# Pair 1 split by graph at the start of an eight-layer graph network kernel, with all five instruction orders planned anew

### What is the reference?

```python
h = jnp.maximum(_layernorm(x, axis=-1), 0.0)
x = x + _L0_gnn_ref(h, adj, ...)      # layers 0, 1
h = jnp.maximum(_layernorm(x, axis=-1), 0.0)
x = x + _L1_gnn_ref(h, adj, ...)      # layer 2
...
# one layer of L0
u = jnp.einsum('bid,bjd->bij', h, h) / temper
a = jax.nn.softmax(u, axis=-1)
delta = a * adjacency_matrix
attn = delta / (jnp.sum(delta, axis=-1, keepdims=True) + 1e-10)
hl, hs, hr = h @ wl.T + b_l, h @ ws.T + b_s, h @ wr.T + b_r
ctx = (einsum(attn * upper, hl) + diag_a[..., None] * hs
       + einsum(attn * lower, hr))
```

### What was edited?

In layer 0 the rows of pair 1 come in two loads, and the norm, the transpose, its parts, the scores and the first projection of that pair are steps of one graph each. The rows of all four graphs stand ahead of the first weight in the load queue. All five lists are ordered anew, with other banks for TensorE's steps, and some steps that either VectorE or GpSimd (or ScalarE) can do change engines. VectorE clears a part of every PSUM bank at the start, and TensorE waits for that. Around nine tenths of the diff are the lists; their first lines are:

```diff
     "sync": (
-        "ldx.0.1 ldx/0.0.0 lda.0.1 ldx/1.0.0 ldt.0.3 ldw.0.0 lda.0.2 ldx.0.2 ldw.1.0 ldt.0.1 ldb.0.0 lda.0.0 ldw.2.0 "
-        "ldr.0.0 ldw.3.0 ldt.0.0 ldx.0.3 ldr.1.0 ldw.4.0 ldw.5.0 lda.0.3 ldt.0.2 tr02.2.0 tr00.2.0 tr10.2.0 tr11.2.0 "
-        "tr12.2.0 tr01.2.0 tr02.2.1 tr00.2.1 tr10.2.1 tr01.2.1 tr12.2.1 tr11.2.1 tr02.2.2 tr01.2.2 tr00.2.2 tr10.2.2 "
...
+        "ldx/0.0.0 ldx/0.0.1 ldx/1.0.1 ldx/1.0.0 ldw.0.0 lda.0.1 lda.0.2 ldb.0.0 ldx.0.2 ldw.2.0 ldw.1.0 lda.0.0 ldr.0.0 "
+        "ldx.0.3 ldt.0.2 ldw.3.0 ldw.5.0 ldt.0.1 ldw.4.0 lda.0.3 ldt.0.0 ldt.0.3 ldr.1.0 tr00.2.0 tr11.2.0 tr10.2.0 "
+        "tr02.2.0 tr12.2.0 tr01.2.0 tr10.2.1 tr02.2.1 tr00.2.1 tr12.2.1 tr01.2.1 tr11.2.1 tr02.2.2 tr00.2.2 tr01.2.2 "
...
     "tensor": (
-        "T/0.0.0@01 T/1.0.0@01 T.0.1@23 u/0.0.0@4 hl/0.0.0@56 u.0.1@2 u/1.0.0@4 hl/1.0.0@56 hl.0.1@01 hr.0.0@34 T.0.2@01 "
...
-        "hr.1.3@01 hs.1.3@23 sc0.2.0@4567 T.2.1@01 sc1.2.0@4567 k.2.1@01 cx.1.3@45 q.2.1@23 v.2.0@01 T.2.2@45 v.2.1@23 "
-        "sc1.2.1@0145 q.2.2@67 sc0.2.1@0145 pv1.2.0@6 pv0.2.0@7 k.2.2@01 T.2.3@23 v.2.2@67 q.2.3@12 sc0.2.2@0345 T.3.0@67 "
...
+        "T/0.0.0@01 T/0.0.1@23 T/1.0.1@23 u/0.0.0@4 T/1.0.0@01 hl/0.0.0@56 u/0.0.1@2 u/1.0.1@2 u/1.0.0@4 hl/0.0.1@01 "
+        "hl/1.0.0@56 hl/1.0.1@01 hr.0.0@34 A.0.0@2 T.0.2@01 A.0.1@5 hr.0.1@67 hs.0.0@34 u.0.2@2 hs.0.1@01 cx.0.0@34 "
...
+        "T.2.0@67 hl.1.3@01 k.2.0@67 q.2.0@01 A.1.3@5 hr.1.3@67 hs.1.3@45 sc0.2.0@0167 T.2.1@23 sc1.2.0@0167 k.2.1@23 "
+        "q.2.1@45 cx.1.3@01 v.2.0@23 T.2.2@45 v.2.1@67 sc1.2.1@0145 q.2.2@23 sc0.2.1@0145 pv1.2.0@2 pv0.2.0@3 k.2.2@01 "
...
     "scalar": (
-        "ln.0.1 ln/0.0.0 ln/1.0.0 Th/0.0.0 wh.0.0 Th/1.0.0 Th.0.1 wh.1.0 un.0.1 un.0.0 ue.0.0 ue.0.1 wh.2.0 rs.0.0 ln.0.2 "
...
+        "ln/0.0.0 ln/0.0.1 Th/0.0.0 ln/1.0.1 wh.0.0 ln/1.0.0 Th/1.0.0 Th/0.0.1 Th/1.0.1 wh.2.0 wh.1.0 un.0.0 ue.0.0 "
...
     "vector": (
-        "x0.0.1 xa.0.1 xv.0.1 x0/0.0.0 xa/0.0.0 xs.0.1 xv/0.0.0 x0/1.0.0 xa/1.0.0 xv/1.0.0 xs/0.0.0 xs/1.0.0 Tl/0.0.0 "
-        "sb1.2.2 sb1.2.1 wl.0.0 Tl/1.0.0 Tl.0.1 x0.0.2 be.0.0 xa.0.2 as.3.1 xv.0.2 um.0.1 um.0.0 wl.1.0 sm1.0.0 sm1.0.1 "
...
+        "x0/0.0.0 xa/0.0.0 xv/0.0.0 x0/0.0.1 xa/0.0.1 xv/0.0.1 xs/0.0.0 x0/1.0.1 xa/1.0.1 xv/1.0.1 xs/0.0.1 x0/1.0.0 "
+        "xa/1.0.0 xv/1.0.0 Tl/0.0.0 xs/1.0.0 xs/1.0.1 wl.0.0 sb1.2.2 sb1.2.1 be.0.0 Tl/1.0.0 Tl/0.0.1 Tl/1.0.1 x0.0.2 "
...
     "gpsimd": (
-        "xp.0.1 xp/0.0.0 xp/1.0.0 xp.0.2 hll.0.1 hrl.0.0 xp.0.3 xs.0.3 am.0.0 am.0.1 hrl.0.1 cp.0.0 hll.0.2 cp.0.1 "
...
+        "xp/0.0.0 xp/0.0.1 xp/1.0.1 xp/1.0.0 xp.0.2 hll.0.1 hll.0.0 xv.0.3 am.0.0 xp.0.3 xs.0.3 am.0.1 cp.0.0 hll.0.2 "
...
+            nc.vector.memset(psum[:, :, BANK - P // 2:BANK], 0.0).then_inc(psum_cleared, 1)
...
             pe.wait_ge(ident_ready, 1)
+            pe.wait_ge(psum_cleared, 1)
```

### What does the profiler show before the change?

How to read it: one execution, slowest core, us unless ns; L and a number is a source line. 1 busy time by engine, 2 the same in 40 slices (tenths; PEclk the granted TensorE clock), 3 DMA queues, 4 the chain that set the end, 5 groups by cost and what they waited for, 6 DMA issues and landing times.

```text
span 359.7 us, 9314 instructions; the slowest of 8 cores (354.9 to 359.7 us)
## 1 busy us (share of the span) xinstructions
PE 325.7 (91%) x3584; PEld 242.6 (67%) x3584; DVE 309.8 (86%) x1008; ACT 243.5 (68%) x531; POOL 204.7 (57%) x206
## 2 busy tenths in 40 slices
PE   0999999999999798299999999999999898979696
PEld 0766677676577576178778888788878685857454
DVE  3799989998989999579897967755789999999995
ACT  3683876664465877489999653656546698999950
POOL 4029436376738995347666435314354667797770
PEclk9999999999999899679999999999999999999999
DMA  7994216101400036909687420010000009186994
GB/s 181 300 318 130 67 67 194 70 3 22 132 3 0 3 59 122 196 22 138 94 126 156 89 66 2 2 46 1 2 2 0 2 5 139 39 120 99 163 153 176
DMA packets 57645, 31.55 MB, mean 88 GB/s; under 512 B 51712, under 2 KB 54272, under 8 KB 57600
## 3 DMA queue, kind: packets, MB, share of 16 engines
q1 hardware_dynamic: 55152, 21.91, 32.1%
q10 hardware_dynamic: 2448, 9.05, 9.0%
HBM read 16.79 MB, written 1.57 MB: 51 GB/s over the span
## 4 chain that ended last, share of the span: by engine, by line
PE 64%; DVE 15%; ACT 7%; DMA 6%; POOL 4%; issue 3%; SPq 1%; DVEq 0%; ACTq 0%
PE psum L1148 19%; PE psum L1149 18%; PE psum L1150 18%; DMA eT<-e 4%; PE psum L1177 4%; ACT scores L1116 4%; PE psum L1223 4%; DVE scores L937 3%; POOL e L638 3%; DMA stage_w<-weights 2%; DVE w_lo L659 2%; ACT e L997 1%; DVE hT L772 1%; DVE abs_h L945 1%; DVE p_lo L723 1%
## 5 line engine op out<-in xcount | busy, mean ns | idle before, releaser
L1148 PE MATMUL psum<-w_hi,hT 128*128 128x384 f16 x264 | 86.3, 327 | 2.5 <-DVE max_h L937 1.4
L1149 PE MATMUL psum<-w_lo,hT 128*128 128x384 f16 x264 | 86.2, 327 | 0.0
L1150 PE MATMUL psum<-w_hi,hT 128*128 128x384 f16 x264 | 86.1, 326 | 0.0
L1148 PE MATMUL psum<-hT,w_hi 128*128 128x256 f16 x288 | 80.1, 278 | 1.9 <-DVE hT L772 1.5
L1149 PE MATMUL psum<-hT,w_hi 128*128 128x256 f16 x288 | 79.9, 278 | 0.0
L1150 PE MATMUL psum<-hT,w_lo 128*128 128x256 f16 x288 | 79.8, 277 | 0.0
L1116 ACT ACTIVATE scores<-scores,max_h 128x128 f32<-128x128 f32 x192 | 59.7, 389 | 1.1 <-DVE abs_h L945 1.0
L638 POOL TENSOR_TENSOR e<-scores,e 128x512 f16<-128x512 f32 x39 | 45.9, 1191 | 25.3 <-ACT e L997 19.1
L571 POOL TENSOR_TENSOR rstd<-sigma,power 128x2 f32<-128x2 f32 (+1 forms) x33 | 23.8, 724 | 32.2 <-DVE sigma L691 30.8
L1148 PEld LDWEIGHTS psum<-w_hi,hT 128*128 128x128 f16 x264 | 25.8, 98 | 19.1 <-DVE max_h L937 1.6
L1150 PEld LDWEIGHTS psum<-w_hi,hT 128*128 128x128 f16 x264 | 25.9, 98 | 17.2 <-issue 0.2
(11 more groups left out here) (128 smaller groups left out, 875.7 us busy)
## 6 DMA issues: line engine op xcount, KB each, us to landing
stage_w<-weights ACTq DMA_DIRECT2D x13, 576.0 KB, 4.3
stage_w<-weights SPq DMA_DIRECT2D x6, 576.0 KB, 8.7
out<-work SPq DMA_DIRECT2D x8, 192.0 KB, 2.0
x_cur<-x SPq DMA_DIRECT2D x3, 384.0 KB, 8.4
row<-rows SPq DMA_DIRECT2D x1, 960.0 KB, 12.2
eT<-e SPq DMA_TRANSPOSE x48, 3.9
row<-rows SPq DMA_DIRECT2D x1, 576.0 KB, 10.0
row<-rows ACTq DMA_DIRECT2D x1, 576.0 KB, 4.4
```

What stands on the lines that cost most here:

```text
L1148: nc.tensor.matmul(dst, lhs[0], rhs[0], start=first, stop=False)
L1149: nc.tensor.matmul(dst, lhs[0], rhs[1], start=False, stop=False)
L1150: return nc.tensor.matmul(dst, lhs[1], rhs[0], start=False, stop=last)
```

### What were the times without the change?

| | us |
|---|---|
| time before, median of 3 runs | 361.95 (360.29 to 362.31) |
| the profiled execution's own time | 361.5 |
| its span, slowest core (1) | 359.7 |
| TensorE busy in it | 325.7 (91%) |
| VectorE busy | 309.8 (86%) |
| ScalarE busy | 243.5 (68%) |
| GpSimd busy | 204.7 (57%) |

### Faster or slower?

Change in run time: +0.59%.

The kernel takes 363.6 us (median of 20 runs, 361.61 to 365.29) against 361.86 us (20 runs): a ratio of 1.0059, with a 95% interval of 1.0044 to 1.0074. It is slower by 0.6%, some 2.1 us. (The ratio is of undisturbed runs, so it can differ from that of the medians.) The profiled execution took 361.61 us, the shortest of the 20, with a span of 359.9 us on its slowest core; a second trace, of a run of 364.92 us on another chip, is read further on.

What follows compares the result with a forecast made beforehand. Loads and the chain behind the first weight bind the first 15 us, then TensorE to about 120 us. 361.95 - 0.3 (start) - 0.5 (small gaps closed) gives 361.2 us, range 357.3 to 364.6 us 8 times in 10.

Steps and rivals of the forecast that it cites:

- the start's 0.3 us: Start, layer 0: first projection starts 1.0 us earlier, some 0.7 us becomes a new TensorE wait, 0.3 us is left.
- What bounds the start: First 15 us: loads and the chain behind the first weight bind; that weight is usable 1.0 us earlier, at about 9.8 us.
- 12.4 to 14.9 us: Start: first weight's low part done at 12.4 us; VectorE's further steps let pair 1's scores start at 14.9, against 15.16.
- It lasts, since TensorE is full from 24 to 60 us.: After the start: the 0.3 us gained there is kept to the end, because TensorE has no gaps from 24 to 60 us.
- New orders over the same work: All the lists after the start: the rest of the change only reorders work; 0.5 us gained from small gaps closed.
- The largest wait, 7.4 us for transposed exponentials, stays.: Stage 2: TensorE's 7.4 us wait, with the lower clock there, stays, give or take 2 us.
- The rival of the prediction: Graph 1's first group of transposing loads comes later, that wait grows 3 us, clock falls: 365 us; chance of slower 0.26.

### Why was the prediction wrong?

The prediction was 361.2 us, a gain of 0.2%; measured was 363.6 us, a loss of 0.6% (0.44 to 0.74%). The main cause of the loss is the new plan of layers 0 and 1: with the lists of those two layers put back (and with them the old places of layer 2's row load and of the low part of weight 13, which stood among their steps), and the rest of the change kept, the kernel took 361.23 us where the kernel before took 363.38 us (ratio 0.9922), against 1.0059 for the whole change. The plan costs 1.4%, some 5 us, and the rest of the change wins 0.8%. The two ratios were measured on different chips, each beside the kernel before. The other half bears them out: the new plan of layers 0 and 1 over the old lists behind it took 369.82 us against 363.38 (ratio 1.0162).

The step of the prediction that failed is that the new orders cost nothing. The sum had 0.5 us of gain for them and let the start's 0.3 us last; in layers 0 and 1 they cost some 5 us. That the measured time still lies in the stated range is in part luck: the prediction also missed the gain of the transposing loads, and the two misses have opposite signs.

- **What bounds the start.** It was said that loads and the chain behind the first weight bind, and that the new steps of VectorE eat most of what the earlier weight gives. The scores of pair 1 do start 2.6 us after the start of the first projection, about as the sum had it (12.4 to 14.9 us), but that is luck: on seven of eight cores TensorE does not wait for VectorE's new steps. The first projection itself is slower, since its products of 384 columns start 0.32 us apart for longer before they come 0.16 us apart. By the next projection that costs 1.1 us, where it cost 0.3 us before; the sum had no term for it. Besides, the weight's high part starts 0.4 us earlier (10.6 to 10.2 us), not 1.0 us. So the scores of pair 1 start 0.3 us later (15.1 to 15.4 us), where 0.3 us earlier was forecast, and by the next projection 0.5 us is lost (21.0 to 21.5 us). Why the rate rises late is open.
- **"It lasts, since TensorE is full from 24 to 60 us."** A full TensorE of the kernel before says nothing of a kernel with other lists. In the new one VectorE is busy 35.24 of those 36 us, and TensorE waits in many short pieces: from 24 to 96 us each core falls another 2.1 to 2.8 us behind its work, where before it lost 1.0 to 1.1 us. That these waits are VectorE's is read from the trace; no run took them away by themselves.
- **"New orders over the same work", worth 0.5 us of small gaps closed.** The new orders brought a new chain instead. The load of layer 2's row went from 86 to over 100 us, behind a weight of 576 KB; GpSimd, which works its list in order, stood for it 1 to 3 us with a step that nobody needed yet; VectorE stood for the product behind it; and the softmax of pair 3 and the whole attention came later. With that one load moved ahead of the weight, the wait is gone on every core and the kernel takes 361.95 us against 361.26 (ratio 1.0026). Against 1.0059 and, on a second chip, 1.0049, this chain would be some 0.2 to 0.3%, 1 us, of the loss. That the wait goes is plain in the trace. What it is worth in time is not shown: the intervals overlap (1.0016 to 1.0083 and 1.0007 to 1.0046), and the kernel after did not run on that chip.
- **"The largest wait, 7.4 us for transposed exponentials, stays."** It went to 0.4 us. The prediction looked at the place of the products and of the transposing loads in their lists, and not at what else uses the DMA engines then. Three weight loads of 576 KB moved from about 140 us to behind 152 us, and the transposing loads land in 3.1 us instead of 8.7. No run moved these loads alone, but each of the two kernels has fast transposing loads away from the weights (3.1 us) and slow ones beside them (8.7 and 9.0 us). Part of this gain is lost again right behind it: from the second product with the values to the transpose of layer 3, pair 0, the same steps take 15.2 us, where they took 12.2.
- **The rival of the prediction**, a wait for the transposing loads that grows, with 365 us, had the direction right and the cause wrong.
- **The split of pair 1** that gives the change its name is a small cost where it stands alone: in the lists of before it made 364.75 us of 363.38 (ratio 1.0034, from 1.0004). The load on VectorE, the obvious suspect with 6.6 us more work ahead of the attention, does not explain the loss by itself: with some 3 us of it taken away or put later the kernel took 366.11 us on the chip where the kernel after took 364.86 us. The late row was still in that kernel, so what load costs without it is not tested.

What remains open is how the loss of layers 0 and 1 divides between VectorE's full list and the order of TensorE's steps once the late row is out, and why a swap of one pair of steps between VectorE and GpSimd gave a ratio of 1.0006 with no shorter wait in its trace.

### What carries over to other kernels?

When several engines work fixed lists, read a new plan for its loads first: which load is issued late, behind how many bytes, which step waits for it, and what stands behind that step in its engine's list. A step that waits for a load and is not needed soon belongs behind the steps that others wait for, or its load far ahead. Keep large loads out of the stretch where small transfers lie on the chain that binds; here that took 3.3 to 7.1 us of waiting, by core, off TensorE.

### What did the runs show of the hardware?

Large loads slowed transposing loads beside them: in the kernel before these took 3.1 us alone and 8.7 us with three weight loads of 576 KB in flight, and in the kernel after 3.1 us alone and 9.0 us beside such loads.

The rate of TensorE at the start did not show in the granted clock. In the kernel before, the products of 384 columns of the first projection went from 0.32 to 0.16 us apart (1.2 to 2.4 GHz) after 0 to 4 of the nine, by core. In the kernel after it was after 4 to 9, though its TensorE had begun its transposes at 6.4 us and not at 9.2. The granted clock reads 1.00 for both.

The granted clock followed the waits. In the kernel before, the slowest core's TensorE stood 6.6 us in one piece in layer 2, and its clock was 0.89 from 120 to 180 us, at the lower level of 1.2 GHz for part of it; in the kernel after no such wait is left, and the clock is 0.97. In the kernel with layers 0 and 1 put back it is 1.00 on the slowest core; in the one with the new layers 0 and 1 and the old lists behind them, where TensorE stands 6.7 us in one piece, it is 0.89. So part of what the better loads gave is clock, and it is in the ratio of 0.9922.

VectorE and GpSimd slowed each other where both worked in SBUF. In the kernel after (timeline, slowest core) the low part of one weight took 2.31 us beside GpSimd's masked weights, and that of another 1.34 us:

```profile
31.38 4.03 POOL L599 TENSOR_TENSOR aT_all<-aT_all,m_ul 128x512 f16<-128x512 f16 x2 [2.25 <-DVE aT_all L662]
...
32.07 2.31 DVE L662 SCALAR_TENSOR_TENSOR w_lo<-stage_w,w_hi 128x1152 f16<-128x1152 f32 x1
...
36.37 1.34 DVE L662 SCALAR_TENSOR_TENSOR w_lo<-stage_w,w_hi 128x1152 f16<-128x1152 f32 x1
```

The pair on GpSimd took 4.03 us there and 2.27 us elsewhere in the list. The Trainium skill ("SBUF — State Buffer", section "SBUF: two separate sides") says that GpSimd and a VectorE operation with two inputs in SBUF share a pair of ports, which one instruction holds to its end while the other waits. Both figures agree with that.
